# A graph layer on one core: all stores of transposed x behind the last store of y, and the accumulator cleared in the loop's first steps

## Chip, cores and metric

One Trainium2 chip, one core. The metric is the device time of one execution in microseconds (us). The kernel's engines are TensorE (PE; weight loads PEld), VectorE (DVE), ScalarE (ACT), GpSimd (POOL) and SyncE (SP). SP does no arithmetic here; it issues transfers on a queue of its own, and POOL issues the indirect ones (gathers and scatters) on another.

## The reference

x has 6250 nodes of 256 numbers; there are 106,250 edges (src, dst), sorted by dst, each with 64 numbers of its own. The layer is a message-passing step, a linear attention and a mixture of 32 experts; only the first two matter here:

```python
xn = layernorm(x)
msgs = silu(concat([xn[src], edge_attr]) @ W + b)
out = segment_sum(msgs, dst)                      # then a layer norm with gamma, beta
q, k, v = split(xn @ Wqkv.T)                      # 8 heads of 64; k and v normalised per head
mix = (q @ (k.T @ v) / n) @ Wout.T + bout
x = x + out + mix
x = x + expert_layer(layernorm(x))
```

## The kernel before

The nodes lie in 49 tiles of 128. Since xn @ W of an edge needs only its source node, y = (normalised x) @ W's upper part + b is worked out once per node, written to DRAM (`y_dram`), and gathered per edge; the edges' own 64 numbers are multiplied in the loop.

**The stretch ahead of the loop** goes over the 49 tiles in units of mostly two. PE turns a unit of x (L1350), ScalarE copies it from PSUM into `acc` (`copy_turned`, L1861), PE multiplies it (L1361), DVE scales it and adds b, into a ring of 20 tiles (`scale_and_bias`, L1642). 20 further tiles follow, gathered "raw" from x for the first 5 chunks of edges, whose products need no `y_dram`. SP stores y in 13 stores of four tiles (`store_y`, L1132; the last one has one tile), and x transposed in 13 stores as well (`store_xt`, L1127, `xt_dram`, 512 KB each but for the last). x transposed is needed again in the loop, for keys and values (`load_kv`, L1122) and for the mix. It stands in `acc` until it is stored; `acc` is afterwards the accumulator of the segment sums, so each part of it is set to zero by ScalarE (`clear_acc`, L1868) once its store has landed. `XT_PARTS` names which stores share a semaphore: who waits for one store waits for all of its part.

Five of the stores of xt stand between the stores of y (`XT_FIRST`, `XT_EARLY`); the other eight come behind the last store of y, after a wait for all y's stores, the attributes of supertile 1 and two weights. Five clears stand among ScalarE's copies of the raw tiles (`CLEAR_AT`), the other eight in the loop's steps 0 to 5 (`CLEARS_AT`), behind the step's SiLU.

**The loop** takes 210 chunks of 512 edges (four gathers of 128 rows each); three chunks make a supertile. In step n of PE's written order stand: the edge product of chunk n+1 (`edge_products`, L1270, "EP(n+1)"), the segment sums of a chunk (`segment_sums`, L1284, "SS": chunk n up to step 2, one chunk behind from step 4 and two behind from step 7; steps 3 and 6 have none), the placing of a supertile (L1293), from step 5 on half a tile's keys and values (L1307). DVE adds the edge product to the gathered rows (`add_products`, L1497), ScalarE applies SiLU (L1822). EP of chunks 3s to 3s+2 needs the attributes of supertile s (L1113). SP loads those of supertile 2 in its step 1, behind everything it has issued before, and those of supertile 3 in its step 4.

**The gathers** (L1196) stand in POOL's queue from chunk 5 on, behind one wait for all stores of y. The messages lie in a ring of 10 chunks: the gathers of chunk n >= 10 wait until the SS of chunk n-10 are done. DVE's first addition into `acc` (L1519, step 6) waits for all 13 clears.

Of the kernel before, what the change touches and what calls it, by code (L numbers as in the profile page):

```python
# [37 lines left out]
NT = -(-N_NODES // P)  # L38
# [5 lines left out]
STORES = -(-NT // STORE)  # L44
# [26 lines left out]
def unit_of(t):  # L71
    return [lo <= t < hi for lo, hi in UNITS].index(True)
# [31 lines left out]
def program(nc, x, attr, src, dst, base_group, base_row, w_gnn, b_gnn, gamma, beta, wq, wk_t, wv_t,  # L104
            wout_t, bout, router_t, router_b, experts, out):
    with ExitStack() as ctx:
# [3 lines left out]
        def sem(name):  # L110
            return ctx.enter_context(nc.semaphore(name))
# [77 lines left out]
        edges_landed = sem("edges_landed")  # L189
        consts_made = sem("consts_made")  # L190

        XT_PARTS = [(0, 5), (5, 7), (7, 9), (9, 11), (11, STORES)]
        xt_stored = [sem(f"xt_stored{part}") for part in range(len(XT_PARTS))]

        def xt_part(m):
            return [lo <= m < hi for lo, hi in XT_PARTS].index(True)

        def wait_xt_stored(engine, m):

            lo, hi = XT_PARTS[xt_part(m)]  # L200
            engine.wait_ge(xt_stored[xt_part(m)], 16 * (hi - lo))
# [486 lines left out]
        with ExitStack() as ctx_b:  # L688
# [34 lines left out]
            def root_after(i):  # L723

                return A_LOADS[i][0]
# [2 lines left out]

                return A_LOADS[i][0]

            XT_FIRST, XT_EARLY = 5, 5
            CLEAR_AT = NT + 8
            CLEARS_AT = [(5,), (6,), (7,), (8,), (9, 10), (11, 12)]
            assert [m for some in CLEARS_AT for m in some] == list(range(XT_EARLY, STORES))

            def x_of(t):
# [362 lines left out]
            with nc.Block(no_gpsimd_drain=True) as block:  # L1099
# [5 lines left out]
                def _(sp):  # L1105
                    def load(s):
                        h = s % 2
                        if s >= 2:

                            sp.wait_ge(edge_summed, (s - 1) * QUADS)  # L1110
                        tiles = attr[:, s:s + 1, :].rearrange("d s (k a ge) -> d (s k) a ge", k=QUADS, a=2)
                        for a in range(2):
                            sp.dma_start(attr_sb[a * D_EDGE:(a + 1) * D_EDGE, h].rearrange("d k g e -> d k (g e)"),  # L1113
                                         tiles[:, :, a, :]).then_inc(attr_landed[h], 16)
# [9 lines left out]
                    def store_xt(m):  # L1124
                        lo, hi = m * STORE, min(m * STORE + STORE, NT)
                        sp.wait_ge(xt_made, unit_of(hi - 1) + 1)
                        sp.dma_start(xt_tiles[:, lo:hi, :], acc[:, lo:hi, :]).then_inc(xt_stored[xt_part(m)], 16)  # L1127

                    def store_y(m):
                        lo, hi = m * STORE, min(m * STORE + STORE, NT)  # L1130
                        sp.wait_ge(y_made, hi)
                        sp.dma_start(y_tiles[:, lo:hi, :], y[:, lo % Y_RING:lo % Y_RING + hi - lo, :]).then_inc(y_stored[m % Y_PARTS], 16)  # L1132
# [2 lines left out]
                    sp.dma_start(b_rows[:, :], b_gnn.to_broadcast([P, D])).then_inc(first_landed, 16)  # L1135
                    for m in range(STORES):
                        store_y(m)
                        if XT_FIRST <= m < XT_FIRST + XT_EARLY:
                            store_xt(m - XT_FIRST)
                        if m == STORES // 2:  # L1140
                            for a in range(2):
                                sp.dma_start(w_edge[a * D_EDGE:(a + 1) * D_EDGE, :], w_gnn[D:D + D_EDGE, :]).then_inc(w_edge_landed, 16)
                            load(0)
# [674 lines left out]
                def _(act):  # L1818
                    def silu(n):
                        c = n % RING_CHUNKS  # L1820
                        act.wait_ge(msg_added, n + 1)
                        act.activation(msg[:, c, :, :], msg[:, c, :, :], ACT.Silu).then_inc(silu_done, 1)  # L1822
# [27 lines left out]
                    def root_of(i):  # L1850
                        lo, hi = A_LOADS[i]
                        act.wait_ge(averaged, i + 1)
                        act.activation(rstd[:, lo:hi], moments[:, lo:hi, 1], ACT.Sqrt, bias=eps[:, 0:1]).then_inc(rooted, 1)

                    def copy_turned(u):
                        lo, hi = UNITS[u]
                        act.wait_ge(turned, u + 1)
                        if lo >= NT + XT_RING:
                            act.wait_ge(y_summed, unit_of(hi - 1 - XT_RING) + 1)
                        out_u = acc[:, lo:hi, :] if hi <= NT else node_work[:, (lo - NT) % XT_RING:(lo - NT) % XT_RING + hi - lo, :]  # L1860
                        act.copy(out_u, banks[:, TURN_BANKS[u % len(TURN_BANKS)], 0:(hi - lo) * D].rearrange("p (t d) -> p t d", d=D)).then_inc(xt_made, 1)  # L1861

                    def clear_acc(m):
                        lo, hi = m * STORE, min(m * STORE + STORE, NT)
                        wait_xt_stored(act, m)
                        act.wait_ge(y_summed, unit_of(hi - 1) + 1)
                        hi = hi if hi < NT else NT + 1
                        act.copy(acc[:, lo:hi, :], empty_row[:, None, 0:D].to_broadcast([P, hi - lo, D])).then_inc(acc_cleared, 1)  # L1868
# [5 lines left out]
                    for u, (lo, hi) in enumerate(UNITS):  # L1874
                        copy_turned(u)
                        for j in range(lo, hi):
                            for i in range(len(A_LOADS)):
                                if j == root_after(i):
                                    root_of(i)
                            if 0 <= j - CLEAR_AT < XT_EARLY:  # L1880
                                clear_acc(j - CLEAR_AT)

                    for n in range(NC):
                        silu(n)
                        if n < len(CLEARS_AT):
                            for m in CLEARS_AT[n]:
                                clear_acc(m)
# [290 lines left out]
```

## Time and profile before

| | |
|---|---|
| Time, median of 3 runs | 1275.65 us (1274.45 to 1275.65) |
| Span of the profiled execution | 1270.0 us |
| Between the span and the median of the runs | 5.65 us |
| PE busy | 1031.5 us (81%) |
| POOL busy | 928.8 us (73%) |
| DVE busy | 838.2 us (66%) |
| ACT busy | 678.5 us (53%) |

The profiled execution's own time is its span and what lies around it, start and end of the program. The shares are means over stages: the stretch ahead of the loop (to about 85 us), the loop (to about 1115 us) and the experts behind it have different limits. Idle time is put down to the event that came last ahead of an instruction; "issue" means that the engine waited for nothing that the profile shows. Which of the waits near the loop's begin are true ones is read from the timelines.

### The profile page before, as it was taken

What the parts mean: (1) busy time and instruction counts of PE and PEld (TensorE: products, weight loads), DVE (VectorE), ACT (ScalarE), POOL (GpSimd) and SP (SyncE); (2) the same over time, 40 slices, a digit from 0 to 9 for tenths busy, and PEclk for the clock granted to TensorE, in tenths of its full rate; (3) what the DMA queues carried; (4) which work ended last, traced back from release to release, by engine and by line L of the source; (5) the groups of instructions that cost most, each with busy time, mean ns of one, the idle gap of its engine ahead of it and who ended that gap; (6) DMA issues with size and microseconds to landing.
All of it is one profiled execution on the core that took longest, in us unless ns stands there. A gap on an engine that the chain in (4) does not pass through costs nothing.

```text
span 1270.0 us, 20078 instructions
## 1 busy us (share of the span) xinstructions
PE 1031.5 (81%) x6623; PEld 602.9 (47%) x6623; DVE 838.2 (66%) x2072; ACT 678.5 (53%) x893; POOL 928.8 (73%) x976
## 2 busy tenths in 40 slices
PE   8988999988888888886666777788788888873873
PEld 7864444444444444443333444455455555553542
DVE  6776666555555555564466677888888888884662
ACT  2346888777767766673224444445444444410772
POOL 4567777777777777777777777777777777774675
PEclk9997999999999999997877888878877777765997
DMA  8987666555666666544645555555555555568561
GB/s 285 327 301 195 173 193 179 160 165 162 167 168 176 170 173 166 164 133 129 158 123 155 153 154 154 154 155 165 154 154 155 157 161 152 147 197 247 167 200 51
DMA packets 140198, 218.99 MB, mean 172 GB/s; under 512 B 23189, under 2 KB 108125, under 8 KB 140096
## 3 DMA queue, kind: packets, MB, share of 16 engines
q0 software_dynamic: 47344, 129.40, 35.0%
q1 hardware_dynamic: 92752, 88.32, 25.2%
q8 instruction: 53, 0.87, 0.3%
q14 instruction: 49, 0.40, 0.1%
HBM read 181.19 MB, written 38.41 MB: 173 GB/s over the span
## 4 chain that ended last, share of the span: by engine, by line
POOL 35%; PE 29%; DVE 15%; issue 15%; DMA 5%; DVEq 0%; ACT 0%; ACTq 0%; POOLq 0%; SPq 0%
POOL msg L1196 33%; PE banks L1270 7%; PE banks L1307 5%; PE banks L1361 4%; DVE msg L1497 4%; DMA msg<-y_dram,src_i 4%; PE banks L1284 4%; PE banks L1293 3%; POOL out L880 1%; PE banks L1350 1%; DMA out<-msg,node 1%; DVE c_stats L486 1%; DVE node_work L531 1%; DVE node_rows L537 1%; DVE node_work L549 1%
## 5 line engine op out<-in xcount | busy, mean ns | idle before, releaser
L1196 POOL DMA_INDIRECT msg<-y_dram,src_i x811 | 783.3, 966 | 260.9 <-issue 239.8
L1497 DVE TENSOR_TENSOR msg<-msg,banks 128x1024 f32<-128x1024 f32 x210 | 256.1, 1220 | 268.2 <-DMA msg<-y_dram,src_i 215.2
L1270 PE MATMUL banks<-w_edge,attr_sb 64*128 64x256 f32 x1680 | 286.1, 466 | 172.0 <-DVE msg L1497 171.8
L1822 ACT ACTIVATE msg<-msg 128x1024 f32<-128x1024 f32 x210 | 222.0, 1057 | 362.4 <-DVE msg L1497 360.9
L1270 PEld LDWEIGHTS banks<-w_edge,attr_sb 64*128 64x128 f32 x1680 | 172.8, 217 | 267.0 <-DVE msg L1497 133.8
L1307 PE MATMUL banks<-node_rows 128*128 128x512 f32 x392 | 193.7, 617 | 0.0
L1284 PE MATMUL banks<-msg,mask 128*32 128x256 f32 x1680 | 158.7, 455 | 0.0
L1307 PEld LDWEIGHTS banks<-node_rows 128*128 128x128 f32 x392 | 70.6, 193 | 77.7 <-issue 66.3
L1822 ACT ACT_TABLE_LOAD x79 | 101.4, 1283 | 1.4
L1293 PE MATMUL banks<-window,place_mask 128*128 128x256 f32 x280 | 92.6, 460 | 0.0
L880 POOL DMA_INDIRECT out<-msg,node x64 | 63.4, 990 | 32.6 <-issue 17.1
L1284 PEld LDWEIGHTS banks<-msg,mask 128*32 128x32 f32 x1680 | 35.3, 116 | 86.3 <-issue 54.8
L1293 PEld LDWEIGHTS banks<-window,place_mask 128*128 128x128 f32 x280 | 55.4, 220 | 41.4 <-issue 35.9
L406 PE MATMUL banks<-w_mix,node_work 128*128 128x256 f32 x196 | 66.2, 470 | 0.0
L1519 DVE TENSOR_TENSOR acc<-acc,banks 128x512 f32 x70 | 47.9, 684 | 23.6 <-PE banks L1293 23.4
L1848 ACT ACT_TABLE_LOAD x49 | 62.9, 1283 | 0.9
L381 POOL DMA_INDIRECT sorted_in<-node_rows,slot_i x49 | 49.4, 1009 | 18.2 <-issue 13.7
L1837 ACT COPY node_rows<-banks 128x512 f32<-128x512 f32 x98 | 55.9, 570 | 8.5 <-PE banks L1307 8.5
L1525 DVE TENSOR_REDUCE head_var<-node_rows 128x16 f32<-128x1024 f32 x49 | 59.3, 1211 | 0.0
L1828 ACT COPY window<-banks 128x256 f32<-128x256 f32 x70 | 25.4, 363 | 62.3 <-PE banks L1284 60.2
L406 PEld LDWEIGHTS banks<-w_mix,node_work 128*128 128x128 f32 x196 | 41.9, 231 | 24.0 <-issue 18.7
L1843 ACT ACTIVATE node_rows<-node_rows 128x1024 f32<-128x1024 f32 x49 | 51.8, 1057 | 1.5
(216 smaller groups left out, 1321.0 us busy)
## 6 DMA issues: line engine op xcount, KB each, us to landing
attr_sb<-in_attr SPq DMA_DIRECT2D x140, 192.0 KB
msg<-y_dram,src_i POOLq DMA_INDIRECT x811
sorted_in<-empty_row SPq DMA_DIRECT2D x16, 650.0 KB
msg<-sorted_in SPq DMA_DIRECT2D x16, 520.0 KB, 4.0
node_rows<-xt_dram SPq DMA_DIRECT2D x49, 128.0 KB
y_dram<-msg SPq DMA_DIRECT2D x12, 512.0 KB, 5.5
xt_dram<-acc SPq DMA_DIRECT2D x12, 512.0 KB, 8.5
node_work<-xt_dram SPq DMA_DIRECT2D x15, 384.0 KB, 3.4
```

Source lines behind the costliest of these rows:

```text
L406: ins = pe.matmul(out_j, c_buf.mix_xt[:, j, h * P:(h + 1) * P], c_buf.w_mix[:, h, :], start=(h == 0), stop=(h == KC - 1))
L880: pool.indirect_dma_start(out, bass.IndirectOffsetOnAxis(ap=node[:, c % HALF:c % HALF + 1], axis=0), result[:, c % HALF, :], None, bounds_ ...
L1196: pool.indirect_dma_start(msg[:, c, g, :], None, y_dram, bass.IndirectOffsetOnAxis(ap=src_i[:, n * GROUPS + g:n * GROUPS + g + 1], axis=0) ...
L1270: ins = pe.matmul(banks[:, a, g * D:(g + 1) * D], attr_sb[rows, s % 2, k, g, :], w_edge[rows, :], start=True, stop=True)
L1284: ins = pe.matmul(banks[g * WINDOW:(g + 1) * WINDOW, 4 + s % 2, 0:D], mask[:, s % 2, k * GROUPS + g, :], msg[:, n % RING_CHUNKS, g, :], st ...
L1293: ins = pe.matmul(banks[:, 4 + s % 2, b * D:(b + 1) * D], place_mask[:, s % 2, b * P:(b + 1) * P], window[:, s % 2, :], start=True, stop=True)
L1307: ins = pe.matmul(banks[:, 2 + u % 2, :], kv_xt[:, t % KV, k * P:(k + 1) * P], wkv[:, k, part * INNER:(part + 1) * INNER], start=(k == 0), ...
L1497: dve.tensor_tensor(m, m, banks[:, 0:2, :], ALU.add).then_inc(msg_added, 1)
L1525: dve.tensor_reduce(head_var[:, :], squares.rearrange("p (g d) -> p g d", d=DH), AX.X, ALU.add).then_inc(var_summed, 1)
L1822: act.activation(msg[:, c, :, :], msg[:, c, :, :], ACT.Silu).then_inc(silu_done, 1)
L1837: act.copy(kv[:, r, part * INNER:(part + 1) * INNER], banks[:, 2 + u % 2, :]).then_inc(kv_copied, 1)
L1848: act.activation(head_var[:, :], head_var[:, :], ACT.Sqrt, bias=head_eps[:, t:t + 1], scale=1.0 / DH).then_inc(heads_rooted, 1)
```

## The change

All 13 stores of xt now stand behind the last store of y, the attributes of supertile 1 and the two weights, in one run; none stands between the stores of y. All 13 clears stand in the loop's steps 0 to 5, two a step and three in the last. The parts of `XT_PARTS` are cut anew to fit: a clear waits for fewer stores than the five of the first part before.

```diff
-        XT_PARTS = [(0, 5), (5, 7), (7, 9), (9, 11), (11, STORES)]
+        XT_PARTS = [(0, 2), (2, 4), (4, 7), (7, 10), (10, STORES)]
...
-            XT_FIRST, XT_EARLY = 5, 5
-            CLEAR_AT = NT + 8
-            CLEARS_AT = [(5,), (6,), (7,), (8,), (9, 10), (11, 12)]
+            XT_EARLY = 0
+            CLEARS_AT = [(0, 1), (2, 3), (4, 5), (6, 7), (8, 9), (10, 11, 12)]
...
                     for m in range(STORES):
                         store_y(m)
-                        if XT_FIRST <= m < XT_FIRST + XT_EARLY:
-                            store_xt(m - XT_FIRST)
...
-                            if 0 <= j - CLEAR_AT < XT_EARLY:
-                                clear_acc(j - CLEAR_AT)
```

The eight stores behind the last store of y were issued by `for m in range(XT_EARLY, STORES): store_xt(m)`, which is unchanged and now runs over all 13.

## Rows read from the trace of the kernel before

**Rows 1.** Page: the chain that ended last, shares of the span by line

```profile
POOL msg L1196 33%; PE banks L1270 7%; PE banks L1307 5%; PE banks L1361 4%; DVE msg L1497 4%; DMA msg<-y_dram,src_i 4%; PE banks L1284 4%; PE banks L1293 3%; POOL out L880 1%; PE banks L1350 1%; DMA out<-msg,node 1%; DVE c_stats L486 1%; DVE node_work L531 1%; DVE node_rows L537 1%; DVE node_work L549 1%
```

**Rows 2.** Gathers' line: page (busy, mean ns | idle, releaser); its waits (us, times)

```profile
L1196 POOL DMA_INDIRECT msg<-y_dram,src_i x811 | 783.3, 966 | 260.9 <-issue 239.8
...
  DMA y_dram<-msg: 14.0, 1
  PE banks L1284: 7.0, 23
```

**Rows 3.** POOL's timeline (start us, us, [idle <-releaser]); then L1284 up to 200.8

```profile
68.53 1.25 POOL L1196 DMA_INDIRECT msg<-y_dram,src_i  x1 [14.05 <-DMA y_dram<-msg]
...
119.47 0.95 POOL L1196 DMA_INDIRECT msg<-y_dram,src_i  x1 [0.30 <-issue]
...
200.91 0.94 POOL L1196 DMA_INDIRECT msg<-y_dram,src_i  x1 [0.30 <-PE banks L1284]
...
1097.73 0.95 POOL L1196 DMA_INDIRECT msg<-y_dram,src_i  x1 [0.30 <-issue]
...
L1284 PE MATMUL banks<-msg,mask x208: 379/403/634, 88.2 to 200.2; 128*32 128x256 f32 x104
```

**Rows 4.** DVE's waits, 230 to 900 us: us in total, times, longest

```profile
DVE msg L1497 <- DMA msg<-y_dram,src_i: 214.9, 94, 4.7
```

**Rows 5.** PE's timeline, 106 to 122 us, columns as in rows 3

```profile
106.67 2.08 PE L1270 MATMUL banks<-w_edge,attr_sb 64*128 64x256 f32 x8 [0.41 <-DVE msg L1497]
108.68 1.08 PE L1284 MATMUL banks<-msg,mask 128*32 128x256 f32 x8
...
111.56 1.88 PE L1307 MATMUL banks<-node_rows 128*128 128x512 f32 x4
113.36 1.14 PE L1270 MATMUL banks<-w_edge,attr_sb 64*128 64x256 f32 x8
...
117.41 0.64 PE L1284 MATMUL banks<-msg,mask 128*32 128x256 f32 x8
...
120.95 0.64 PE L1284 MATMUL banks<-msg,mask 128*32 128x256 f32 x8
```

**Rows 6.** DVE's timeline, then the landing of y's stores, 55 to 70 us

```profile
63.70 0.47 DVE L1642 SCALAR_TENSOR_TENSOR msg<-banks,mask,window 128x256 f32<-128x256 f32 x1
...
DMA to landing us min/median/max: 3.5/4.2/4.4
```

**Rows 7.** ScalarE's groups, 72 to 79 us; its timeline; the chain's piece

```profile
L1868 ACT COPY acc<-empty_row 128x1024 f32<-128x1024 f32 x5 | 5.0, 1039 | 0.0
...
89.58 1.06 ACT L1822 ACTIVATE msg<-msg 128x1024 f32<-128x1024 f32 x1 [0.47 <-DVE msg L1497]
...
73.02 1.05 ACT acc L1868
```

**Rows 8.** SP's timeline; landing; its queue at 69:76, 76:92, 92:105, 104.6:104.8 (packets, MB, share)

```profile
82.74 1.81 SPq L1127 DMA_DIRECT2D xt_dram<-acc  x1
...
93.75 2.47 SPq L1113 DMA_DIRECT2D attr_sb<-in_attr  x2
...
DMA to landing us min/median/max: 8.1/8.6/9.1
...
q1 hardware_dynamic: 1098, 1.57, 72.4%
...
q1 hardware_dynamic: 4544, 4.52, 80.3%
...
q1 hardware_dynamic: 1910, 1.43, 39.7%
...
q1 hardware_dynamic: 3, 0.00, 3.2%
```

**Rows 9.** Stretches: sum, PE busy (count), granted clock, DMA share, GB/s

```profile
98.00:110.00 12.00, 8.73 (x45) 0.50 0.80 200
...
112.00:116.00 4.00, 4.00 (x16) 1.00 0.46 134
```

## The prediction

> **What bounds the kernel now.** I read four views in this order. First the page: the chain that ended last is to a third the gathers of y on POOL [rows 1]. Next the line of those gathers. There are 811 of them, 783.3 us of work; of 260.9 us idle ahead of them 239.8 are "issue", 14.0 are one wait for a store of y, and 7.0 are 23 waits named "PE banks L1284" [rows 2]. POOL's own timeline shows what those 23 are: the gather at 200.91, "released" by L1284, had 0.30 us of idle ahead of it, as has the gather at 119.47 that waited for nothing [rows 3]. So POOL waits once, until 68.53, and then runs without a pause: 783.3 + 260.9 - 14.0 = 1030.2 us, and 68.5 + 1030.2 = 1098.7, where the last gather ends [rows 3]. Third, DVE's waits: between 230 and 900 us its addition (L1497) waited for gathers 94 times, 214.9 us [rows 4]. The loop is faster than POOL once it has caught up with it, so a delay of POOL moves the end by as much, and a gain in the loop's early steps moves nothing.
>
> That leaves two ways to move the end: the start of the first gather, and a wait of POOL for a ring slot. The gather of chunk n waits until the segment sums (SS) of chunk n-10 are done. Chunk 5 is POOL's first and four gathers, 5.0 us, make a chunk, so chunk 15 starts with the 41st gather, at 119.47 [rows 3], and needs SS(5). PE's timeline, the fourth view, has SS(5) from 117.41 for 0.64, done at 118.05 [rows 5]. **The slack is 1.42 us.** Chunk 14 (5.0 sooner, SS(4) done by 109.76) has 4.7, chunk 16 (5.0 later, SS(6) done by 121.59) has 2.9 [rows 3, 5]. All else hangs on this slack.
>
> **The change, part by part.**
> *Start of the gathers: 0.* POOL waits for all stores of y. DVE makes the last tile of y at 63.70 + 0.47 = 64.17, and only then can SP issue the last store; the three last stores land in 3.5 to 4.4 us [rows 6]. The early stores of xt could only stand in the way of that landing. At best the store that took 4.4 takes 3.5 too: a gain of 0 to 0.9. I take 0, since PE and DVE, not the transfers, set when the last tile is made.
>
> *ScalarE before the loop: 0 at the end.* Five clears, 5.0 us, leave the stretch from 72 to 79 us [rows 7]. They delay copies that PE multiplies by, so the loop may start sooner, by at most these 5.0; some 2 us if DVE is next. POOL does not follow the loop, so this is worth nothing by itself.
>
> *ScalarE in steps 0 to 5: 0.* Each of steps 0, 1, 2, 3 and 5 gets one more clear of 1.04 us [rows 7]. The cover is ScalarE's idle time ahead of each SiLU; the thinnest is 0.47, ahead of the SiLU of step 1 [rows 7]. That one comes 0.6 late, and POOL asks for SS(1) only at chunk 11, near 99.5. The clears also wait for the stores of xt. The last of these lands 8.1 to 9.1 us after its issue at 82.74, at 91.8 at the latest [rows 8]; moved by the 9.3 us worked out below it lands at 101, and the clear that needs it stands behind the SiLU of step 5, which follows the same addition as the product PE began at 106.67 [rows 5]. The tenth store, which step 3 waits for, lands some 4 us before that, at 97. So no wait, though step 3 is near one. Without that cover DVE's first addition into acc, at step 6, would wait as long.
>
> *SP's queue: this is the cost.* Between the last store of y and the load of the edge attributes for supertile 2 (L1113, issued at 93.75 [rows 8]) SP issues 13 stores of xt in place of 8; seven constants and three loads of xt stand behind them as before. The five more are 5 x 512 KB = 2.62 MB. How much later does the attribute load land? Between 76 and 92 us SP's queue moves 4.52 MB, 0.283 MB/us, and takes 80.3% of the engines' time; POOL's gathers have the rest [rows 8]. So 2.62 / 0.283 = **9.3 us**. Bounds: with the engines to itself that queue would move 0.283 / 0.803 = 0.352 MB/us, 7.4 us; at the pace of its whole stretch from 69 to 105 us, (1.57 + 4.52 + 1.43) / 36 = 0.209 MB/us, 12.5 us [rows 8]. I take 9.3, as the moved stores are of the kind that fill the stretch from 76 on.
> The attribute load is the last thing in the queue, and the queue's last packets are seen between 104.6 and 104.8 [rows 8]; I put its landing at 105.0. (It has no row of its own.) PE's first product from it, edge product 6 (EP(6)), began at 106.67 and waited only for DVE [rows 5]: 1.7 us of cover. After the change the load lands at 105.0 + 9.3 = 114.3, and EP(6) begins 114.3 - 106.67 = 7.6 us later. Nothing that PE does behind it can go ahead: SS(4), the placing, the keys and values, EP(7), EP(8) and SS(5) all stand behind it in PE's order, 118.05 - 106.67 = 11.4 us of work and waits [rows 5]. SS(5) ends 7.6 later, and POOL, with 1.4 of slack, **waits 6.2 us**, at chunks 14 and 15 together. Chunk 16 then finds SS(6) in time: PE comes 3.5 us after SS(5) with it, POOL 5.0 [rows 3, 5].
> Bounds: with 7.4, EP(6) is 5.7 late and POOL waits 4.3; with 12.5, 10.8 and 9.4. One term may come on top. PE idles for longer ahead of EP(6). The granted clock was 0.50 (1.2 GHz) from 98 to 110 us, a stretch in which PE kept waiting for DVE (8.73 of 12 us busy), and 1.00 (2.4 GHz) from 112 on [rows 9]. EP(6) took 2.08 at the low level and EP(7) 1.14 at the high one [rows 5]; if EP(7) and the keys and values before it (1.88) fall to the low level, that is 0.94 + 1.88 x 0.94 / 1.14 = 2.5 us more. I take 0, as PE's work behind EP(6) is the same as now, and keep 2.5 for the upper end.
>
> The queue's tail has a row: from 104.6 to 104.8 three packets take 3.2% of the engines' time [rows 8], so few of the 16 engines still work for this queue while the others are through with it. The Trainium skill ("DMA: Bandwidth & Descriptors", section "Latency and other measured facts") says that engines 7 and 15 are usually slower than the others. Were it one slow engine, never idle, that sets the landing, the five stores would cost the pace of the whole stretch and not of its fullest part: by that rule POOL would wait 9.4, and the time would be 1285.1.
>
> *The sum.* 0 + 0 + 0 + 6.2: span 1270.0 + 6.2 = 1276.2. Around the span lie 1275.65 - 1270.0 = 5.65 us to the median of the runs shown, so **1281.9 us**. (With the bounds 1279.9 and 1285.1, with the clock's term 1287.6.)
>
> **The rivals.**
> 1. *The load's lateness is covered: no change.* It may land 1.7 + 1.4 = 3.1 us later for nothing. If the queue hardly grows (the five stores being taken up by idle time of the engines), POOL never waits and the time is 1275.7. For it: from 92 to 105 us SP's queue moves only 1.43 MB, so there is room [rows 8]. Against: that room lies behind the stretch in which the stores stand. It decides where the five stores cost under 3.1 us (no change at all) or 5.7 (within 2.6); both lie below my lower bound of 7.4.
> 2. *Faster: the chain as the profile writes it.* The chain does not follow POOL from 68.5 on; it runs through a clear at 73.02 and the loop, and steps over to POOL at 200.91 [rows 7, 3]. Were that step a true wait, the clears would count: some 2 us to 5.0, 1273.7 to 1270.7, say 1272. Against it stands the 0.30, POOL's usual gap. And the gather at 200.91, the first of chunk 31, needs SS(21), while 208 matmuls of L1284, eight to a chunk, had begun by 200.8: SS(25) [rows 3]. It decides only if POOL had any true wait after 68.5.
> 3. *Slower still by the clock:* as forecast, and the low clock lasts over EP(7): 6.2 + 2.5, time 1284.4. For it: waits of PE no longer than now went with the fall [rows 9]; against it, PE's work behind EP(6) runs on as now.
>
> **How the numbers follow.** Forecast (POOL waits 4.3 to 9.4): 0.62. Rival 1: 0.21. Rival 2: 0.07. Rival 3: 0.10. What a measurement of this kernel can tell from no change is about 0.2%, 2.6 us. The forecast and rival 3 lie above it: slower 0.72; same 0.21; faster 0.07. The range takes in rival 1 with the spread of the runs shown at the low end (1274.5) and the upper bound with the clock's term (1287.6); rival 2 is left out. The forecast's own range is 1279.9 to 1285.1.
>
> **What would show it.** Right: the first gather of y still starts at 68.5 (within 0.9); SP issues the attribute load of supertile 2 near 103; EP(6) begins at 112.4 to 117.5, with PE idle ahead of it and DVE long done; POOL has true waits for L1284 of 4 to 9 us in total between 113 and 126 and none after; the last gather ends that much later than 1098.7. Wrong: EP(6) still released by DVE (rival 1); the last gather sooner without an earlier start (rival 2). If the first gather starts over 1 us sooner, my reading of the stores of y was wrong.

## The result, and the profile after

The changed kernel takes 1280.7 us (median of 4 runs, 1280.2 to 1285.16) against 1275.65 of the kernel before; the ratio is 1.005, 95% interval 1.0035 to 1.0065, so 4.5 to 8.3 us slower. 1281.9 was forecast. (Ratios here are those on record; they differ by up to 0.001 from the quotient of the two medians.)

First the page of the changed kernel: its span, the chain by engine and by line, and the group of the gathers, the line that answers to the first of [rows 2] (the line is now L1193: busy us, mean ns | idle before).

```profile
span 1278.3 us, 20078 instructions
...
POOL 30%; PE 28%; DVE 19%; issue 14%; DMA 7%; SPq 2%; DVEq 0%; POOLq 0%; ACT 0%
POOL msg L1193 29%; PE banks L1267 8%; DVE msg L1494 4%; PE banks L1281 4%; PE banks L1290 3%; PE banks L1358 3%; DMA msg<-y_dram,src_i 3%; PE banks L1304 3%; DMA out<-msg,node 1%; DVE c_stats L486 1%; DVE node_work L531 1%; DVE node_work L549 1%; POOL out L879 1%; PE banks L1347 1%; DVE node_rows L537 1%
...
L1193 POOL DMA_INDIRECT msg<-y_dram,src_i x811 | 786.8, 970 | 264.9 <-issue 252.3
```


The chain names POOL's gathers with 29%, not 33% [rows 1], and has DMA at 7% and SP's queue at 2%. The gathers have 264.9 us of idle ahead of them in place of 260.9. (The 12.69 us ahead of the first of them is the wait for the stores of y, as in [rows 3], though the profile names no releaser here.) POOL's timeline (start us, us, idle ahead and its releaser) says where; these rows answer to [rows 3].

```profile
66.74 0.95 POOL L1193 DMA_INDIRECT msg<-y_dram,src_i  x1 [12.69 <-issue]
...
115.32 0.95 POOL L1193 DMA_INDIRECT msg<-y_dram,src_i  x1 [2.51 <-PE banks L1281]
...
123.41 0.94 POOL L1193 DMA_INDIRECT msg<-y_dram,src_i  x1 [3.38 <-PE banks L1281]
...
1104.73 1.02 POOL L1193 DMA_INDIRECT msg<-y_dram,src_i  x1 [0.30 <-issue]
```


Two true waits have come, 2.51 us at the 37th gather, the first of chunk 14, and 3.38 at the 41st, the first of chunk 15. Without the usual 0.30 of each they are 5.3 us. Behind them POOL again runs without a pause, as its waits from 130 us on show (in total, times, longest): none is over 0.3.

```profile
POOL msg L1193 <- issue: 226.8, 744, 0.3
POOL msg L1193 <- PE banks L1281: 6.7, 22, 0.3
```


PE's timeline, for [rows 5]. Edge product 6 is the row at 111.93: PE sat 7.03 us ahead of it, released by the DMA of the edge attributes. SS(4) is the row at 113.94, SS(5) that at 122.47, SS(6) that at 126.01. POOL's two waits end 0.3 us after SS(4) and SS(5) do (115.0 and 123.1).

```profile
101.81 2.08 PE L1267 MATMUL banks<-w_edge,attr_sb 64*128 64x256 f32 x8 [1.57 <-DVE msg L1494]
103.81 1.08 PE L1281 MATMUL banks<-msg,mask 128*32 128x256 f32 x8
111.93 2.08 PE L1267 MATMUL banks<-w_edge,attr_sb 64*128 64x256 f32 x8 [7.03 <-DMA attr_sb<-in_attr]
113.94 1.08 PE L1281 MATMUL banks<-msg,mask 128*32 128x256 f32 x8
...
118.42 1.14 PE L1267 MATMUL banks<-w_edge,attr_sb 64*128 64x256 f32 x8
...
122.47 0.64 PE L1281 MATMUL banks<-msg,mask 128*32 128x256 f32 x8
...
126.01 0.64 PE L1281 MATMUL banks<-msg,mask 128*32 128x256 f32 x8
```


SP's timeline, for [rows 8]. The 13 stores of xt take 22.62 us to issue in place of 14.16 for eight, and the attribute load goes out at 100.91 in place of 93.75, though the stores begin 1.8 us sooner. (A load is two transfers; the four rows merged here are those of supertiles 2 and 3.)

```profile
58.20 5.77 SPq L1131 DMA_DIRECT2D y_dram<-msg  x3
...
68.59 22.62 SPq L1126 DMA_DIRECT2D xt_dram<-acc  x13
...
100.91 4.27 SPq L1112 DMA_DIRECT2D attr_sb<-in_attr  x4
```

The late stores in the kernel before:

```profile
70.39 14.16 SPq L1127 DMA_DIRECT2D xt_dram<-acc  x8
```


The chain of waits of the changed kernel names the step itself (start us, us, what): the first half of the load is issued in 0.60 us, the second half lands 10.3 us after that, and edge product 6 follows.

```profile
100.91 0.60 SPq L1112
101.55 10.33 DMA attr_sb<-in_attr
111.93 2.08 PE banks L1267 x8
```


The sum of the two profiles: the first gather starts 1.8 us sooner (66.74, not 68.53), the two waits cost 5.3, the work of the 811 gathers 3.5 more (786.8, not 783.3), and the stretch from the last gather's start (1104.73, not 1097.73) to the end of the span 1.3 more (173.6, not 172.3): together 8.3, the difference of the spans. Only the 5.3 is put down to the change. The other three are no larger than the differences among the profiles of all kernels here: first gathers start from 66.7 to 69.2, 811 gathers take 783.3 to 788.8 us of work, and the last stretch 171.8 to 175.6. That the spans differ by more than the medians (5.05) fits this: span and time of the changed kernel's profiled execution are 1278.3 and 1280.5, so only 2.2 us lie around that span, and with some 2 us around its 1270.0 the execution profiled before was one of the quicker of its kernel.

### The profile page after: what moved, and what is told of

Same layout as the page of the kernel before. It is cut to its first block, busy times and chain, and to the rows that moved or that the text cites. A ratio compares the mean times of both kernels' runs of the same rounds, so it can differ in the third digit from the quotient of the medians.

```text
span 1278.3 us, 20078 instructions
## 1 busy us (share of the span) xinstructions
PE 1045.4 (82%) x6623; PEld 608.7 (48%) x6623; DVE 838.7 (66%) x2072; ACT 678.9 (53%) x893; POOL 932.6 (73%) x976
## 4 chain that ended last, share of the span: by engine, by line
POOL 30%; PE 28%; DVE 19%; issue 14%; DMA 7%; SPq 2%; DVEq 0%; POOLq 0%; ACT 0%
POOL msg L1193 29%; PE banks L1267 8%; DVE msg L1494 4%; PE banks L1281 4%; PE banks L1290 3%; PE banks L1358 3%; DMA msg<-y_dram,src_i 3%; PE banks L1304 3%; DMA out<-msg,node 1%; DVE c_stats L486 1%; DVE node_work L531 1%; DVE node_work L549 1%; POOL out L879 1%; PE banks L1347 1%; DVE node_rows L537 1%
## 5 line engine op out<-in xcount | busy, mean ns | idle before, releaser
L1193 POOL DMA_INDIRECT msg<-y_dram,src_i x811 | 786.8, 970 | 264.9 <-issue 252.3
L1267 PE MATMUL banks<-w_edge,attr_sb 64*128 64x256 f32 x1680 | 290.9, 472 | 165.6 <-DVE msg L1494 158.3
L1290 PE MATMUL banks<-window,place_mask 128*128 128x256 f32 x280 | 97.6, 480 | 0.0
L1290 PEld LDWEIGHTS banks<-window,place_mask 128*128 128x128 f32 x280 | 58.0, 230 | 43.3 <-issue 37.0
L406 PE MATMUL banks<-w_mix,node_work 128*128 128x256 f32 x196 | 70.2, 493 | 0.0
L406 PEld LDWEIGHTS banks<-w_mix,node_work 128*128 128x128 f32 x196 | 43.9, 242 | 25.3 <-issue 19.5
```

Source lines behind the costliest of these rows:

```text
L406: ins = pe.matmul(out_j, c_buf.mix_xt[:, j, h * P:(h + 1) * P], c_buf.w_mix[:, h, :], start=(h == 0), stop=(h == KC - 1))
L1193: pool.indirect_dma_start(msg[:, c, g, :], None, y_dram, bass.IndirectOffsetOnAxis(ap=src_i[:, n * GROUPS + g:n * GROUPS + g + 1], axis=0) ...
L1267: ins = pe.matmul(banks[:, a, g * D:(g + 1) * D], attr_sb[rows, s % 2, k, g, :], w_edge[rows, :], start=True, stop=True)
L1290: ins = pe.matmul(banks[:, 4 + s % 2, b * D:(b + 1) * D], place_mask[:, s % 2, b * P:(b + 1) * P], window[:, s % 2, :], start=True, stop=True)
```

## The experiments

The theory: five more stores in SP's queue make the attribute load of supertile 2 land late, PE waits for it with all that stands behind, and POOL waits for the ring slot. The rivals: the clears in the loop's first steps; the lower clock; the lateness of PE as such, without POOL; and that the chain is to be taken at its word. The kernel before took 1275.43 us (median of 26 runs) beside the first four experiments, and 1274.36 (29 runs) beside the last three; its single runs spread from 1270.3 to 1279.4.

**The attribute load ahead of the constants.** The three loads of xt (`load_kv`) move with it.

```diff
                         store_xt(m)
+                    load(2)
+                    for t in range(KV):
+                        load_kv(t)
                     sp.dma_start(wq_sb[:, :, :], ...
...
-                    for t in range(KV):
-                        load_kv(t)
                     for n in range(NC):
                         s = supertile_at(n, -5)
-                        if s is not None and s >= 2:
+                        if s is not None and s >= 3:
                             load(s)
```

> The changed kernel with one thing moved: SP issues the attribute load of supertile 2 and the three loads of xt directly behind the 13 stores of xt, ahead of the seven constants. Theory (the place of the attribute load in SP's queue makes POOL wait): the load is issued near 92 in place of 101 us and lands some 9 us sooner, near 103; PE's edge product 6 is released by DVE again, POOL has no wait over 0.30 us after its first gather, and the earlier first gather (66.7) stays: 1275.65 - 1.8 = 1273.9 us, some 7 us under the changed kernel. Rival (the 13 clears on ScalarE in steps 0 to 5 make the loop late): nothing of ScalarE changes here, POOL still waits 5.9 us, 1280.7 us. Rival (PE's clock): as long as the low clock lasts, SS(5) stays late, 1280 us or so.

1276.5 us, ratio to the kernel before 0.9999 (0.9987 to 1.0012). SP's timeline, then edge product 6 on PE's, then POOL's waits over all the loop:

```profile
70.73 23.36 SPq L1126 DMA_DIRECT2D xt_dram<-acc  x13
94.13 2.55 SPq L1112 DMA_DIRECT2D attr_sb<-in_attr  x2
```


```profile
105.92 2.08 PE L1268 MATMUL banks<-w_edge,attr_sb 64*128 64x256 f32 x8 [0.40 <-DVE msg L1495]
```


```profile
POOL msg L1194 <- issue: 236.0, 774, 0.3
POOL msg L1194 <- DMA y_dram<-msg: 14.5, 1, 14.5
POOL msg L1194 <- PE banks L1282: 11.0, 36, 0.3
```


The load goes out at 94.13, behind the 13 stores but ahead of the seven constants; DVE, not a DMA, releases the product, and POOL has no wait but the first. All stores of xt still stand behind the last of y and all 13 clears in the loop. So it is the load's place in the queue that costs. The other half of the expectation, 1.8 us gained at the first gather and a time of 1273.9, failed: that gather starts at 68.9 here.

**The clears alone.**

```diff
 kernel before:
-            CLEARS_AT = [(5,), (6,), (7,), (8,), (9, 10), (11, 12)]
+            CLEARS_AT = [(0, 1), (2, 3), (4, 5), (6, 7), (8, 9), (10, 11, 12)]
...
-                            if 0 <= j - CLEAR_AT < XT_EARLY:
-                                clear_acc(j - CLEAR_AT)
```

> The kernel before with the second half of the change alone: all 13 clears in steps 0 to 5, the stores of xt where they were before. Theory: the attribute load lands as before (105), POOL waits nowhere, first gather at 68.5; the loop begins about 1.6 us sooner, as in the changed kernel, which POOL does not follow: 1275.7 us, within 1. Rival (the clears cost it): about 1280.7. Rival (the chain of waits at its word: the clears ahead of the loop count): 2 us less or more, some 1273.

1275.4 us, ratio 1.0001 (0.9991 to 1.001). POOL's waits and edge product 6:

```profile
POOL msg L1196 <- DMA y_dram<-msg: 14.9, 1, 14.9
POOL msg L1196 <- PE banks L1284: 8.5, 28, 0.3
```


```profile
105.88 2.08 PE L1270 MATMUL banks<-w_edge,attr_sb 64*128 64x256 f32 x8 [0.65 <-DMA attr_sb<-in_attr]
```


The second half of the change is worth nothing in either direction. The product is 0.8 us sooner than in [rows 5], as the loop begins 1.0 sooner (edge product 0 at 83.47, not 84.51); now the load is the last to arrive, with 0.65 of idle, at 105.9. Its stores began 0.7 us later (71.09, not 70.39), so my 105.0 for its landing in the kernel before was near.

**Three more stores, not five.**

```diff
 changed kernel:
-            XT_EARLY = 0
+            XT_FIRST, XT_EARLY = 5, 2
...
                         store_y(m)
+                        if XT_FIRST <= m < XT_FIRST + XT_EARLY:
+                            store_xt(m - XT_FIRST)
```

> The changed kernel with two of the 13 stores of xt still between the stores of y (behind the sixth and the seventh): three more than before behind the last store of y, not five. Theory (1.86 us of queue per store): the attribute load lands 5.6 us later than before, not 9.3, edge product 6 waits about 3.4 us of the 7.0, and POOL waits about 2.2 us in place of 5.9. The first gather starts at 66.7 to 67.3. So 1275.65 - 1.5 + 2.2 = 1276.4 us. Rival (clears): as the changed kernel, 1280.7. Rival (any late store is enough): the same.

1278.65 us, ratio 1.0021 (1.0005 to 1.0036), 0.6 to 4.6 us. Edge product 6, and POOL's one wait:

```profile
108.23 2.08 PE L1269 MATMUL banks<-w_edge,attr_sb 64*128 64x256 f32 x8 [2.89 <-DMA attr_sb<-in_attr]
```


```profile
119.00 0.94 POOL L1195 DMA_INDIRECT msg<-y_dram,src_i  x1 [0.75 <-PE banks L1283]
```


The product waits 2.89 us for the load (3.4 expected), and POOL 0.75, only 0.45 over its usual gap (2.2 expected), in the profiled execution. That execution was a quick one: two of the eight runs took 1271.4 and 1272.3 us, the other six 1278.1 to 1280.5, and what those six waited for no trace shows. PE's wait lies between those for no store and for five; the time, somewhat above the 1276.4 expected, is too uncertain to size what three stores cost.

**Five more stores, nothing else.** Besides the lines shown, SP waits for the five to land, far behind them, ahead of the experts.

```diff
 kernel before, behind its eight late stores of xt:
+                    sp.wait_ge(zeroed, 2)
+                    for c in range(5):
+                        sp.dma_start(spare_dram[c, :, :, :],
+                                     empty_row[:, None, 0:D].to_broadcast([P, STORE, D])).then_inc(spare_stored, 16)
```

> The kernel before, in which SP issues five more stores of 512 KB (zeros into spare DRAM) behind the eight late stores of xt; early stores and clears stay as before. It isolates the queue. Theory: the attribute load lands 9 us later, edge product 6 waits 6 to 8 us for it, POOL waits some 6 us (its first gather is not sooner, so its slack at chunk 15 is 1.4 as before), and the time is 1275.65 + 6 = 1281.9 us. Rival (clears, or the loop's phase): the clears are as before, so 1275.7.

1284.55 us, ratio 1.007 (1.0055 to 1.0084), 7.0 to 10.7 us. Edge product 6, POOL's two waits, and the load's piece of the chain of waits:

```profile
115.73 2.08 PE L1276 MATMUL banks<-w_edge,attr_sb 64*128 64x256 f32 x8 [8.92 <-DMA attr_sb<-in_attr]
```


```profile
119.12 0.95 POOL L1202 DMA_INDIRECT msg<-y_dram,src_i  x1 [5.48 <-PE banks L1290]
...
126.84 0.95 POOL L1202 DMA_INDIRECT msg<-y_dram,src_i  x1 [3.01 <-PE banks L1290]
```


```profile
102.10 2.90 SPq L1115
...
105.04 10.64 DMA attr_sb<-in_attr
```


Clears and early stores are as before, and the slowdown is there: the queue alone does it, 8.92 us of wait on PE and 7.9 on POOL (8.49 less the usual 0.30 of each). By the profiles that is more than the change costs (5.3) and than the 6 us expected. Edge product 6 is 3.8 us later than in the changed kernel: 1.2 is the later start of the stores (69.84, not 68.59), 2.3 the issue of the load's first half, which took SP 2.90 us in place of 0.60, and 0.3 the way to the landing (10.64, not 10.33). Why SP was held longer there was not tried.

**PE as late, POOL with slack.** The two steps without segment sums are set later, so that SS(5) stands directly behind edge product 6. Once on the changed kernel, once, as a control, on the kernel before:

```diff
-                SS_LATER = (3, 6)
+                SS_LATER = (9, 12)
```

> The changed kernel with the two steps in which PE leaves out segment sums set later (steps 9 and 12 in place of 3 and 6), so that SS(5) stands in step 5, directly behind edge product 6 and SS(4), and not two steps on. SP's queue is as in the changed kernel: PE still waits some 7 us for the attributes ahead of edge product 6. Theory (only POOL's wait for a ring slot moves the end): SS(4) is through before that wait, SS(5) ends near 115, chunk 15 is wanted at 117.7 or later, POOL waits nowhere, and the time is that of the kernel before, 1275.4 +- 1. Rival (PE's own lateness of 7 us goes to the end): as the changed kernel, 1280.7.

> The control for the run with the segment sums set later: the kernel before with the same edit alone. Theory: POOL had no wait to lose, so nothing changes, 1275.4 +- 1. If it is faster by some us, the edit works for another reason and the comparison of the two is what counts.

Changed kernel with the edit: 1275.52 us, ratio to the kernel before 1.0006 (0.9993 to 1.0019). Control: 1274.76, 1.0002 (0.9989 to 1.0014). PE's timeline of the first, then POOL's waits over all its loop:

```profile
103.50 0.64 PE L1281 MATMUL banks<-msg,mask 128*32 128x256 f32 x8
114.56 2.08 PE L1267 MATMUL banks<-w_edge,attr_sb 64*128 64x256 f32 x8 [10.42 <-DMA attr_sb<-in_attr]
116.57 1.08 PE L1281 MATMUL banks<-msg,mask 128*32 128x256 f32 x8
```


```profile
POOL msg L1193 <- issue: 240.1, 788, 0.3
POOL msg L1193 <- DMA y_dram<-msg: 14.7, 1, 14.7
POOL msg L1193 <- PE banks L1281: 6.7, 22, 0.3
```


This run separates the theory from its nearest rival. PE waits for the attributes even longer, 10.42 us, and its edge product 6 is 7.9 us later than before the change; but with the new order of the segment sums SS(4) (at 103.50) and SS(5) (at 116.57) are in time, POOL has no wait but the first, and the loss is gone (the interval allows at most 2.4 us). The late load and a late PE cost nothing by themselves; the ring slot is what passes them on.

**A version for fewer gathers.** Since POOL idles 14 us ahead of its first gather and not after, six chunks were gathered raw in place of five (`RAW_CHUNKS = 6`, the ring of y 16 tiles, `Y_PARTS = 4`), with the order of the first experiment and the edit of the last.

> A version that takes the reading of the bound at its word: POOL idles 14 us ahead of its first gather of y and never after. The changed kernel with the attribute load of supertile 2 and the loads of xt ahead of the constants, the segment sums left out in steps 9 and 12, and six chunks gathered raw from x ahead of the loop in place of five (the ring of y is 16 tiles for it). Four gathers of y fewer (807 in all) at 1.27 us: 5 us less for POOL, if the loop, which begins some 4 us later, keeps SS(5) and SS(6) ahead of chunks 15 and 16. Theory: 1275.4 - 5 = 1270.4 us if POOL waits nowhere; each us that it waits is added. Rival (POOL doesn't set the end): 1275 or, by the longer stretch ahead of the loop, up to 1280.

1277.55 us, ratio 1.0027 (1.0015 to 1.0038): slower than the kernel before. POOL's timeline, then PE's (edge product 0 and SS(0)):

```profile
67.81 0.94 POOL L1194 DMA_INDIRECT msg<-y_dram,src_i  x1 [8.80 <-DMA y_dram<-msg]
...
92.58 0.95 POOL L1194 DMA_INDIRECT msg<-y_dram,src_i  x1 [5.06 <-PE banks L1282]
```


```profile
87.92 1.13 PE L1268 MATMUL banks<-w_edge,attr_sb 64*128 64x256 f32 x8
...
91.64 0.64 PE L1282 MATMUL banks<-msg,mask 128*32 128x256 f32 x8
```


The loop begins 3.4 us later (edge product 0 at 87.92, in the kernel before at 84.51), SS(0) ends at 92.3, and chunk 10 waits 5.06 us for it: the ring takes back the 5.1 us of four gathers. It is the mechanism of the change once more, at chunk 10. That accounts for no gain; the loss of 1.9 to 4.8 us on top of it is not explained. No version tried here beats the kernel before.

## Why the prediction was right, and where a step was off

*What bounds the kernel, and the slack.* As predicted. POOL's line from the first to the last gather carries the end; the slack of 1.4 us at chunk 15 decided, and with more slack there (the edit of `SS_LATER`) the same late load costs nothing.

*SP's queue.* Right in kind, near in size, and the nearness is in part luck. Forecast was a landing 9.3 us later and edge product 6 at 114.3; it began at 111.93. But SP's stores began 1.8 us sooner in that execution; from the begin of the stores, the product is 111.93 - 68.59 = 43.3 us on, against 105.0 - 70.39 = 34.6 for the landing before (105.88 - 71.09 = 34.8 in the run with the clears alone, where the load itself released the product): 8.7 us of queue. The same sum gives 9.3 in the run with the later segment sums (114.56 - 70.70 = 43.9) and 11.3 in the run with five more stores (45.9). So the bounds of 7.4 and 12.5 hold, but not each execution keeps to the pace of the fullest stretch, which I chose.

The traces show where the time goes: SP can issue the load only later. It goes out 32.3 us after the begin of the stores (100.91 - 68.59), not 23.4 (93.75 - 70.39), 9.0 later; behind the issue of its first half the way to the product is 10.3 us, and 9.7 to 11.6 in the four experiments in which the load released the product. The room behind 92 us of which rival 1 spoke was there and was used: from 92 to 105 us SP's queue moves 3.23 MB (packets, MB, share), where [rows 8] have 1.43, and the load is late all the same.

```profile
q1 hardware_dynamic: 3704, 3.23, 73.9%
```

That the landing is set by the slowest engines, the reading behind the upper bound of 12.5, is neither shown nor excluded by this. Of the sentence of the Trainium skill that engines 7 and 15 are usually slower ("DMA: Bandwidth & Descriptors", section "Latency and other measured facts") no run here shows anything, as these rows name no engine.

One condition the prediction left out: by the code, SP also waits for the edge products of the first supertile before it issues this load. In the control with `SS_LATER` alone SP had issued all else by 90.28 us and the load at 93.46, right behind edge product 2 (92.23 to 93.36). It is not what delays the load after the change (edge product 2 ends at 91.9 there), but a shorter queue than the one before could not bring the load much sooner.

*POOL's wait.* 6.2 forecast, 5.3 in the profile, at chunks 14 and 15 as said and at none after. From edge product 6 to the end of SS(5) PE takes 11.2 us (111.93 to 123.11), 11.4 forecast. The timed runs give 6.4 for the whole change (4.5 to 8.3).

*The clock.* The term of 2.5 us was rightly left at 0. The granted clock of the changed kernel by stretch (sum, PE busy, clock, DMA share, GB/s; for [rows 9]):

```profile
98.00:110.00 12.00, 5.17 (x24) 0.50 1.02 280
110.00:112.00 2.00, 0.07 (x2) 0.50 1.10 361
112.00:116.00 4.00, 4.00 (x19) 0.50 0.55 188
116.00:120.00 4.00, 4.00 (x16) 0.95 0.32 96
```


PE was idle for most of 104 to 112 us, and the low level (0.50, 1.2 GHz) lasts some 5 us longer, but edge product 7 (118.42) takes 1.14 us as before.

*The clears.* 0, as forecast; the loop begins 1.6 us sooner (edge product 0 at 82.88, not 84.51), where some 2 were forecast. ScalarE's timeline around its tightest places in the changed kernel shows how little cover was left:

```profile
88.34 1.05 ACT L1819 ACTIVATE msg<-msg 128x1024 f32<-128x1024 f32 x1
...
105.19 1.06 ACT L1819 ACTIVATE msg<-msg 128x1024 f32<-128x1024 f32 x1 [0.20 <-DVE msg L1494]
106.15 2.49 ACT L1865 COPY acc<-empty_row 128x1024 f32<-128x1024 f32 x3
```


The SiLU of step 1 follows a pair of clears with no idle left ahead of it, where 0.47 stood in [rows 7]; and the last three clears begin at 106.15, right behind their SiLU, so the stores they wait for had landed.

*The start of the first gather: the step that missed.* I took 0, with at most 0.9 to gain, and wrote that a start over 1 us sooner would show my reading of the stores of y wrong. It started 1.8 sooner. Some 0.6 of it is that y was made sooner (its last three stores are issued from 58.20, not 58.75), 1.2 that they land sooner; the landing, min, median and max:

```profile
DMA to landing us min/median/max: 2.3/2.9/3.1
```


Against 3.5/4.2/4.4 in [rows 6] that looks like the gain of clear engines. The experiments show no such gain: those with no early stores start their first gather at 68.9, 68.8 and 67.8, those with all five early stores at 69.2, 67.0 and 68.0. The means with the two kernels themselves are 68.1 and 68.2. Nor does the landing change the wait: SP begins the stores 1.85 us after POOL's first gather in both kernels (68.59 and 66.74, 70.39 and 68.53), so a sooner landing of y moves the stores of xt with it. What failed is the size of the scatter, which I had put at 0.9 from one execution; the value of 0 stands, as the run with the load ahead of the constants shows (ratio 0.9999).

*The sum.* "5.65 us around the span" was misread: 1.5 to 2.5 us lie around it in the runs here, and the rest is that the profiled execution was quicker than the median. It did no harm only because the sum was a difference.

## What to carry to other kernels

Before a transfer is moved behind another on a queue, look at what is last in that queue and how much cover its reader has; here 1.7 us of cover and 1.4 of slack stood against 9 us of stores. A wait named after a semaphore is a true one only if its idle time is over the engine's usual gap, 0.30 us for POOL here. Where one engine runs without a pause from its first to its last instruction, a delay elsewhere counts only by the ring slot or semaphore on which that engine would wait, and that slack can be read from two timelines.

## What the runs showed that was not expected

The same kernel's executions differ by more than the three times shown ahead of the prediction: 1270.3 to 1279.4 us for the kernel before. Part of that is the work of the gathers: 811 of them took 783.3 to 788.8 us in the profiles, the longest single one 1.57 to 1.97 us against a least of 0.94. Its cause is open; a difference of 5 us between two single profiles of this kernel says nothing yet.
